# A bias product widened from 32 to 128 rows, and new issue orders on four engines

### What does this kernel compute?

```python
x = x + attn0(layernorm(x))   # 16 query heads, 4 key/value heads of 64, LoRA of rank 8, rotary positions
x = x + experts0(layernorm(x))
x = x + attn1(layernorm(x))   # 16 heads of 8
x = x + experts1(layernorm(x))  # 32 experts of 64 in 8 groups, best 4 groups, best 4 experts, one shared expert

def experts0(x):              # 8 experts, hidden size 512, best 2 of 8 by a router with a language term
    ...
    h = gelu(einsum('bsd,edh->bseh', x, w1) + b1)
    expert_out = einsum('bseh,ehd->bsed', h, w2) + b2
    sel = take_along_axis(expert_out, top_i[..., None], axis=2)
    return (top_p[..., None] * sel).sum(axis=2)
```

### Which lines change?

`cwT0` becomes the whole 128x256 tile that the second expert layer uses later as `cwT1`. VectorE sets it to zero once at the start, the copies of the turned weights write its rows 0 to 31, and the bias product takes all 128 rows of it and of `b2_0` (whose rows 8 and up are zero, by a memset that was there before). The form of instruction with 32 contracted rows is gone. Beside this the four order strings are written anew; the sets of pieces are the same, only their places differ. The diff is cut to the parts of the orders with the ends of the layers, and the rest whole.

```diff
--- before.py
+++ after.py
@@ -81,52 +81,52 @@
...
 TENSOR_ORDER = (
-    "foldw xT0 foldw*2 roped*2 foldw roped*2 foldo*2 values roped scores roped scores foldo*2 roped scores xT0 "
...
-    "up0*2 down0*2 up0 fill1 up0 fill1 max1 up0 down0 max1 down0 max1*2 down0 max1 up0 max1 down0 max1 again1 "
-    "max1 up0*2 max1 down0 up0 down0 max1*2 down0*2 max1 down0*2 exp1 max1*2 exp1 again1 exp1 max1 exp1 again1 "
-    "turn3 exp1*2 max1 qkv1*2 again1 exp1*2 out1 exp1*2 fill1*2 exp1*2 out1 exp1 max1 exp1 out1 exp1 max1 fill1 "
-    "exp1 fill1 max1*2 out1 max1 again1 token1 max1 exp1*2 max1*2 exp1 attn1 max1 exp1 again1 max1 project1 max1 "
-    "exp1 out1 max1 exp1 max1 exp1*2 max1 again1 max1 turn4 out1 exp1 max1 exp1 logits1 exp1 again1 exp1 up1 "
-    "exp1*2 up1 exp1*2 out1 up1 out1 token1 up1 cw1 attn1 up1 project1 up1*4 turn4 up1*2 logits1 up1*2 down1 up1 "
-    "down1 up1 down1*2 up1*3 down1*2 up1*2 down1 up1 cw1 up1*10 down1*3 up1*2 down1 up1 down1*7")
+    "foldw xT0 foldw*2 roped*2 foldw roped*2 foldo*2 values roped foldo scores roped scores foldo roped scores "
...
+    "fill1*2 up0 down0*2 up0 fill1*2 up0 down0 max1 up0 down0 max1 down0 max1 down0 max1 up0 max1 up0 max1 up0 "
+    "max1 up0 again1 max1 down0 max1 again1 max1 down0 max1 down0*3 max1 down0 exp1 again1 exp1 max1*2 exp1*2 "
+    "turn3 max1 exp1*2 max1 qkv1 exp1 qkv1 again1 exp1*2 out1 exp1*2 fill1*2 exp1 out1 max1 exp1*2 fill1 out1 "
+    "max1 exp1*2 fill1 max1*2 out1 max1 again1 token1 max1*2 exp1*2 max1 attn1 exp1*2 max1 again1 max1 project1 "
+    "max1 exp1*2 max1 out1 max1 exp1 again1 exp1 max1*2 turn4 exp1 out1 max1 exp1 logits1 exp1*2 again1 up1 "
+    "exp1*2 up1 exp1*2 out1*2 up1 token1 up1 cw1 attn1 up1 project1 up1*3 down1 up1 turn4 up1*2 logits1 up1*4 "
+    "down1*2 up1 down1*2 up1*2 down1 up1*2 down1 up1 cw1 up1*4 down1 up1*5 down1 up1 down1 up1*3 down1*8")
...
 SCALAR_ORDER = (
-    "exp1*2 out1 exp1*2 fill1 exp1 fill1 exp1 out1 exp1 alone1 out1 exp1*3 fill1*2 out1 again1 alone1 exp1*3 "
-    "again1 exp1 out1 exp1*4 again1 exp1*3 gate1 again1 exp1 out1 exp1*4 out1 up1 out1 up1*11 gate1 up1*22")
...
+    "exp1*2 alone1 fill1 out1 exp1*2 fill1 out1 again1 alone1 exp1*3 again1 exp1*2 out1 exp1*2 again1 exp1*4 "
+    "gate1 again1 exp1*3 out1 exp1*2 out1 up1 out1 up1*11 gate1 up1*22")
...
 VECTOR_ORDER = (
-    "probT side0 inv side0*7 probT side0*2 probT*2 side0*10 side1*3 side0 side1 side0 side1*4 side0 down0 side1*2 "
-    "down0 side1 down0 side1 low1 side1*5 down0 side1 low1 side1*5 down0 low1 down0 side1 low1 down0 side1*5 "
-    "down0 side0*9 side1 side0 side1 down0*2 max1 down0 side0 max1*5 down0 max1 down0 max1*3 down0*2 max1*2 down0 "
-    "side1*3 max1*2 side1 max1 side1*2 max1 side1*5 alone1 max1*4 alone1 max1 side0 max1 side0 max1*2 side0 "
...
+    "inv side0*3 probT side0*2 probT side0*2 probT side0*11 side1*2 side0 side1*3 low1 side1*2 side0 side1 down0 "
+    "side1*2 down0 side1*2 down0 side1*5 down0 side1 low1 side1*10 down0*2 side1 low1 down0*2 side0*4 side1 "
+    "side0*3 side1 side0*3 down0*2 max1 down0 max1 down0 max1*3 down0 max1*4 down0 max1 low1 down0 max1*2 down0 "
+    "side1*3 max1 side1 max1 side1*2 max1*2 side1*4 side0 alone1 side1 max1*4 alone1 max1 side0 max1 side0 max1*2 "
...
 POOL_ORDER = (
-    "low1*2 low low1*2 high low root0 scale low1*2 scale low1 clear1 root1 pads1 padv1 pads1 low1 root0 rows1*2 "
-    "clear1 padv1 root1 rows1*2 root0 root1")
...
+    "scale low1*2 root0 low scale low1 pads1 load1 low1 pads1 clear1 low1*2 scale padv1 root1 root0 rows1*2 padv1 "
+    "clear1 root1 rows1*2 root0 root1")
...
@@ -243,8 +243,8 @@
         top8, topi, topf = sb("top8", [P, 2, T, 8]), sb("topi", [P, 2, T, 8], U32), sb("topf", [P, 2, T, 8])
         cw0 = sb("cw0", [P, NS, T, PAD1])
         cw1 = sb("cw1", [P, T, P])
-        cwT0 = probs[0:PAD1, 15 * S:16 * S]
         cwT1 = sb("cwT1", [P, S])
+        cwT0 = cwT1
 
 
         qkv1 = v_area[:, 0:T * 3 * D].rearrange("p (t c) -> p t c", t=T)
@@ -748,7 +748,7 @@
 
                         pe.wait_ge(added0, 2)
                     for t in range(T):
-                        mm = pe.matmul(bank[6][:, t * D:(t + 1) * D], cwT0[:, t * P:(t + 1) * P], b2_0[0:PAD1, :],
+                        mm = pe.matmul(bank[6][:, t * D:(t + 1) * D], cwT0[:, t * P:(t + 1) * P], b2_0[:, :],
                                        start=True, stop=True)
                     mm.then_inc(biases0_psum, 1)
 
@@ -1355,6 +1355,7 @@
                     dve.memset(lora_w[n], 0.0).then_inc(lora_zeroed, 1)
                 own = Chain(dve, dve_own)
                 link, step, after = own.link, own.step, own.after
+                step(dve.memset(cwT0[:, :], 0.0))
 
                 def norm(s, src):
 
@@ -1579,7 +1580,7 @@
 
                 def copy_cwT0(s):
                     dve.wait_ge(cwT0_psum, s + 1)
-                    dve.tensor_copy(cwT0[:, :], bank[7 - s][0:PAD1, 0:S]).then_inc(cwT0_ready, 1)
+                    dve.tensor_copy(cwT0[0:PAD1, :], bank[7 - s][0:PAD1, 0:S]).then_inc(cwT0_ready, 1)
                     yield
 
                 def norm_third(s):
```

More of the change, by code:

```diff
@@ L83 @@
 TENSOR_ORDER = (
-    "foldw xT0 foldw*2 roped*2 foldw roped*2 foldo*2 values roped scores roped scores foldo*2 roped scores xT0 "
-    "turnp roped scores turnp roped turnp*2 roped scores turnp roped outs turnp roped scores turnp values turnp "
-    "scores roped scores turnp roped turnp outs turnp*2 roped scores turnp roped scores turnp roped turnp outs "
-    "turnp roped scores*2 turnp*2 roped turnp outs turnp roped turnp*2 scores*2 project0*2 scores turnp*2 outs "
[10 rows of a table removed]
-SCALAR_ORDER = (
[L100 to L103, removed]
[3 rows of a table removed]
@@ L108 @@
-VECTOR_ORDER = (
[L109 to L114, removed]
[8 rows of a table removed]
@@ L124 @@
-POOL_ORDER = (
-    "root0 loww*3 sum high loww root1 low load0 sum high low sum*2 high*2 scale low*2 foldo sum high sum low "
-    "foldo scale sum high low high sum low high sum high sum low low1 low scale high sum low1 high low low1 sum "
-    "scale high sum low*2 high sum low1*3 high low*2 low1 sum scale sum low1 high low load1 low1 sum scale high "
-    "low1*2 low low1*2 high low root0 scale low1*2 scale low1 clear1 root1 pads1 padv1 pads1 low1 root0 rows1*2 "
-    "clear1 padv1 root1 rows1*2 root0 root1")
+    "foldw xT0 foldw*2 roped*2 foldw roped*2 foldo*2 values roped foldo scores roped scores foldo roped scores "
@@ new lines @@
+    "xT0 turnp*2 roped scores roped turnp*2 roped scores turnp roped outs scores turnp*2 roped scores turnp "
+    "values turnp*2 roped scores turnp roped outs scores turnp roped turnp*2 roped scores turnp roped turnp outs "
+    "turnp roped scores*2 turnp roped turnp outs turnp roped turnp*2 scores*2 project0*2 scores turnp*2 outs "
[10 rows of a table added]
+SCALAR_ORDER = (
+    "highw*2 ropek highw*2 high*2 foldo high values exps*2 scale*2 exps*2 foldo scale*2 exps*2 scale exps*2 scale "
+    "exps scale*2 exps scale exps scale values exps scale pair scale exps*3 scale*2 exps*2 scale*2 pair scale "
+    "exps*3 pair scale*2 exps scale exps scale*2 exps*2 pair exps scale exps scale*3 exps*2 scale exps scale pair "
[4 rows of a table added]
@@ new lines @@
+VECTOR_ORDER = (
+    "side0*4 sumw side0 rows1 sumw side0 sumw spin*2 side1 sumw spin sum*2 spin low side1 low sum spin side1 low "
+    "max*2 spin inv max side1 inv spin max side1*2 max probT inv*2 spin max probT spin max inv probT spin max "
+    "probT inv probT inv max spin max inv max inv probT*2 spin inv max probT inv max*2 probT spin inv probT*2 "
+    "max*2 inv spin inv*2 max probT spin inv max probT spin probT inv probT max probT spin max inv probT inv*2 "
+    "spin max*4 inv spin probT inv probT*2 spin max*3 probT inv*2 probT side0 inv max inv side0*2 probT side0 "
+    "probT inv max side0 max inv probT*2 max inv probT side0 inv probT side0 max side0 probT side0 inv side0*2 "
[8 rows of a table added]
@@ new lines @@
+POOL_ORDER = (
+    "root0 loww*3 sum high loww root1 low load0 sum*2 high low sum high*2 scale low*2 foldo sum*2 high low high "
+    "low sum foldo scale low1 sum high low sum low1 high low high sum low high scale low sum high low1 sum low1 "
+    "scale sum high low*2 sum high low1*3 high low1 sum scale low sum low high low sum low1*2 high low high low1 "
+    "scale low1*2 root0 low scale low1 pads1 load1 low1 pads1 clear1 low1*2 scale padv1 root1 root0 rows1*2 padv1 "
+    "clear1 root1 rows1*2 root0 root1")
```

### Where does the old version spend its time?

One profiled execution on the slowest core, in us unless ns is written; L12 is line 12 of the kernel. 1 busy time (PEld: TensorE's weight loads), 2 busy tenths in 40 slices (PEclk: granted clock), 3 DMA queues, 4 the chain that ended last, 5 costly groups with the idle time before them and its releaser, 6 DMA issues.

```text
span 228.7 us, 5497 instructions; the slowest of 8 cores (227.5 to 228.7 us)
## 1 busy us (share of the span) xinstructions
PE 220.2 (96%) x1878; PEld 194.8 (85%) x1878; DVE 176.1 (77%) x532; ACT 146.8 (64%) x380; POOL 78.2 (34%) x130
## 2 busy tenths in 40 slices
PE   8989999999999999999999999899999899999995
PEld 6877878778886789999999999876777689998995
DVE  4799998899879956567558185893798998998592
ACT  2548989999889872499535624669757835635320
POOL 5669999999985404100010202101110000000000
PEclk9999999999999999999999999999999999999999
DMA  4999970003591099518400110601000007700960
GB/s 108 264 114 325 337 245 1 0 3 95 159 304 59 12 274 154 125 19 232 146 0 0 49 46 3 185 0 26 23 0 4 3 7 186 183 0 34 217 148 23
DMA packets 7368, 23.53 MB, mean 103 GB/s; under 512 B 1781, under 2 KB 3470, under 8 KB 6574
## 3 DMA queue, kind: packets, MB, share of 16 engines
q1 hardware_dynamic: 6046, 14.90, 25.6%
q0 software_dynamic: 1120, 8.19, 12.9%
q10 hardware_dynamic: 176, 0.09, 0.2%
HBM read 22.07 MB, written 0.33 MB: 98 GB/s over the span
## 4 chain that ended last, share of the span: by engine, by line
PE 73%; DVE 19%; DMA 3%; issue 3%; POOL 0%; ACT 0%; SPq 0%; DVEq 0%; POOLq 0%
PE bank L730 12%; PE bank L547 10%; PE bank L542 7%; PE bank L674 7%; PE bank L544 6%; PE bank L543 6%; PE bank L638 5%; PE bank L928 4%; PE bank L686 3%; PE bank L795 3%; PE bank L559 3%; DMA wqkv<-cw_rows 2%; PE bank L827 2%; PE bank L841 2%; DVE xn L1372 2%
## 5 line engine op out<-in xcount | busy, mean ns | idle before, releaser
L1110 ACT ACTIVATE h_area<-bank,b 128x256 f32<-128x256 f32 x64 | 25.6, 476 | 26.4 <-PE bank L730 19.9
L730 PE MATMUL bank<-w,h_area 128*128 128x128 f32 x256 | 32.4, 275 | 0.0
L1069 ACT ACTIVATE probs<-bank,nmax 128x256 f32<-128x256 f32 x64 | 29.8, 484 | 3.4 <-DVE nmax L1449 2.8
L730 PEld LDWEIGHTS bank<-w,h_area 128*128 128x128 f32 x256 | 30.7, 192 | 0.0
L1155 ACT ACTIVATE k_area<-bank,b 128x256 f32<-128x256 f32 x34 | 15.9, 477 | 19.9 <-PE bank L544 18.8
L1207 POOL TENSOR_TENSOR rstd<-var,minus_half 128x2 f32<-128x2 f32 x8 | 5.6, 703 | 65.6 <-DVE var L1367 65.6
L542 PE MATMUL bank<-xT_l,w_h 128*128 128x256 f32 x88 | 26.2, 298 | 0.3 <-DVE w L1744 0.3
L1076 ACT ACTIVATE probs<-probs,rsums 128x256 f32<-128x256 f32 x56 | 25.2, 519 | 0.9 <-DVE rsums L1460 0.9
L544 PE MATMUL bank<-xT_h,w_h 128*128 128x256 f32 x88 | 24.8, 282 | 0.0
L1127 ACT ACTIVATE probs<-bank 128x512 f32<-128x512 f32 x32 | 18.3, 601 | 5.9 <-PE bank L827 5.7
L1449 DVE TENSOR_REDUCE nmax<-bank 128x2 f32<-128x512 f32 x32 | 21.5, 679 | 0.5 <-PE bank L638 0.2
(11 more groups left out here) (224 smaller groups left out, 576.4 us busy)
## 6 DMA issues: line engine op xcount, KB each, us to landing
w_h<-in_w POOLq DMA_DIRECT2D x1, 2176.0 KB, 11.0
stage<-in_w SPq DMA_DIRECT2D x4, 544.0 KB, 5.0
stage<-in_w SPq DMA_DIRECT2D x4, 512.0 KB, 6.9
w<-in_w SPq DMA_DIRECT2D x1, 2048.0 KB, 19.9
w_0h<-in_w POOLq DMA_DIRECT2D x1, 2048.0 KB, 13.8
w_0l<-cw_rows SPq DMA_DIRECT2D x8, 256.0 KB, 6.1
wqkv<-in_zeros POOLq DMA_DIRECT2D x1, 1536.0 KB, 12.2
wqkv<-cw_rows SPq DMA_DIRECT2D x6, 256.0 KB, 6.3
```

Of the source, the lines that this page charges most:

```text
L730: mm = pe.matmul(bank[4 + ee % 2][:, t * D:(t + 1) * D], hT[:, (ee % 2) * 4 + c, t * P:(t + 1) * P], w2_0[:, 4 * (ee % E0) + c, :], start= ...
L1069: act.activation(prob[:, i % 4, t, :], s_bank(i)[:, t * S:(t + 1) * S], ACT.Exp, bias=nmax[:, i % 4, t:t + 1], accum_out=psums[:, i % 4, t ...
L1110: act.activation(hT[:, c % 8, :], bank[n % 2][:, c % 2 * S:(c % 2 + 1) * S], ACT.Gelu, bias=b1_0[:, c % C0:c % C0 + 1]).then_inc(hid0_read ...
```

### How fast was the old version?

| | before |
|---|---|
| time, median of 3 runs | 230.61 us |
| time of the profiled execution | 230.51 us |
| its span on the slowest core | 228.7 us |
| TensorE busy | 220.2 us (96%) |
| VectorE busy | 176.1 us (77%) |
| ScalarE busy | 146.8 us (64%) |
| GpSimd busy | 78.2 us (34%) |
| spans of the 8 cores | 227.5 to 228.7 us |
| granted TensorE clock | 1.00 on all cores |
| chain that ended last | TensorE 73%, VectorE 19%, DMA 3%, issue 3% |

### Did it help?

About level: a run takes 0.36% less time than it did.

The changed kernel takes 229.95 us (median of 9 runs, 229.76 to 230.38); before takes 230.81 us in the runs beside it. The ratio is 0.9964 with an interval of 0.9951 to 0.9977: 0.8 us gained, between 0.5 and 1.1 us. The profiled execution spans 226.5 to 228.5 us on its eight cores (mean 227.4), before 227.5 to 228.7 us (mean 228.2).

A forecast was written before the change was run, and what follows sets the result against it. TensorE was taken to bound the kernel (busy 220.2 of 228.7 us), so only its idle gaps could change: 230.6 - 0.05 (form) - 0.6 (gaps) + 0.3 (given back), about 230.3 us, range 229.4 to 231.3 us.

The forecast's parts named there:

- The form: Bias product's eight 32-row records, 296 ns against 275 ns with 128 rows, pipelined: 0.0 to 0.1 us gained.
- The orders: TensorE's idle gaps: 0.6 us gained of 3.74 us, 0.3 us given back where in-order queues meet waits placed differently.
- a score product between the projections: Stretch from 147 us: one more score product covers TensorE's wait for the second sequence's serial chain, mostly on VectorE.
- The memset: New 128x256 memset on VectorE before the first normalization, where VectorE waits for the input: 0.0 us.
- The way to the other side: VectorE chains, gaps from 147 and 177 us: one 0.6 to 0.7 us delay each, about 231.5 us; slower 0.29.

The follow-up runs named there:

- the one with the old start: The changed kernel with the orders of before up to TensorE's first `outs`, then the new orders without what is done: ratio 1.021 (1.0189 to 1.0232).

### Why was the prediction right in its time and wrong in its cause?

The measured 229.95 us lie in the range of 229.4 to 231.3 us, and faster was the likeliest direction. The cause given for it was wrong.

The main cause is the form of the bias product. TensorE pays 0.3 to 0.4 us to go from 128-row into 32-row products and back, and the kernel did so twice: 0.7 us with the old orders and 0.75 us with the new, most of the 0.8 us gained. Eight more products with 32 rows made the kernel 3.14 us slower than eight more with 128 rows, on cores that kept the full clock (undisturbed cores). The change of form alone gave a ratio of 0.9967 at an equal clock. The new orders alone left undisturbed cores at 228.22 us, against 228.18 us before and 227.36 us with both.

**The form, counted as 0.0 to 0.1 us: wrong, this step failed.** I compared the durations of records, 296 ns with 32 rows and 275 ns with 128, and took even the difference as hidden, since the products are pipelined. A record's duration doesn't contain what its neighbours lose. The price stood in the trace of before as distances between starts. At the second bias product the eight records ahead of it took 0.98 us from their first start to its own, where the kernel with only the form changed takes 0.89 us, and its own four took 0.64 us instead of 0.45. Its first weight load also started with its matmul and not ahead of it. The Trainium skill states the rule in "TensorEngine Tiling (Array Packing)", section "Tiling Modes": "Mode switching requires drain". The traces agree that a switch costs time, 0.3 to 0.4 us there and back. The page "TensorE: Matmul & The Clock Gate" of the Trainium skill, section "Why this matters for your kernels", has a single product with 32 contracted rows take the same time as one with 128. The records agree (270 to 275 ns for most of either; the first of each 32-row product lasts 372 ns, which made the mean 296 ns). A stream of 128-row products with one of 32 rows in it doesn't.

**The orders, counted as 0.3 us net (0.6 gained at TensorE's gaps, 0.3 given back): the net came out near, the terms did not, and that is luck.** Where both kernels had the same mean clock, the new orders alone were 0.25 us faster (229.79 against 230.04 us), and undisturbed cores show no gain (228.22 against 228.18 us), so they are worth 0.0 to 0.3 us. In the four stretches from which I took the 0.6 us (16 to 24, 74 to 92, 147 to 156 and 177 to 185 us), TensorE's idle time fell by 0.15 us, from 3.72 to 3.57 us in the mean of the cores. From 147 to 156 us I expected the wait to be covered by a score product between the projections; there it rose from 1.25 to 1.51 us. Won was instead 0.55 us at the start, which I had left apart: the same products from 8 to 30 us took 21.0 us where they took 21.6 us. Behind 30 us the orders won 1.6 us in four stretches and lost 1.7 us in four others.

**The memset, counted as 0.0 us: nearly right.** Setting the tile to zero takes 0.27 us and ends at 3.02 us. On a core whose input landed late the first norm started at 3.44 us all the same; on one whose input was there it started at 3.02 us, right behind the memset, so at most 0.27 us are lost on the cores that are ahead anyway.

**The way to the other side, a step of one chain held up on VectorE, put at 231.5 us:** by its own terms (no gap covered, two delays of 0.6 to 0.7 us) it comes to about 231.85 us. Something like it happened, and not where I looked: on one core of the eight TensorE idled 1.1 us more than on the others between 24 and 60 us, and that core ended last, at 228.5 us against a mean of 227.4 us. Which step held it up was not followed. Three of the four other traces with the new orders throughout show such a core or two, with 0.7 to 1.1 us more; the 16 cores traced with the old orders show none.

### What carries over to other kernels?

Before a small product is cut to its real number of rows, look at the form of its neighbours: going over to one product of 32 rows in a stream of 128-row products and back cost 0.4 us here, more than the 0.22 us of the product itself, and rows of zeros took that cost away. Read such costs from the starts of records and of weight loads, not from durations or busy shares: TensorE counted as busy through all of it. And when an order is found anew, judge it stretch by stretch, between points with the same work behind them: here about 2 us were won in five stretches, and most of them were lost again in four others.

### What did the runs show of the hardware?

In the experiments the granted clock stood at its higher level (2.4 GHz, 1.00 in the records) but for some microseconds, mostly between 90 and 125 us, in which the records show 0.81 of it, on some cores and in most executions. In none of the traces had TensorE idled in the 10 us before it fell to this level. The two cores of a pair (0 and 1, 2 and 3, and so on) had it together. Windows of a core in the run with the form alone (bounds and length, busy us of TensorE, weight loads, VectorE, ScalarE and GpSimd, granted clock, DMA share, GB/s):

```profile
108.00:111.00 3.00, 3.00 (x27) 3.00 (x27) 1.79 (x4) 1.60 (x5) 0.00 (x0) 0.95 0.41 151
114.00:117.00 3.00, 3.00 (x25) 3.00 (x24) 1.91 (x10) 1.70 (x5) 0.49 (x1) 0.81 0.00 0
117.00:120.00 3.00, 3.00 (x24) 2.97 (x24) 1.45 (x4) 0.19 (x1) 0.20 (x1) 0.81 0.00 0
126.00:129.00 3.00, 3.00 (x29) 3.00 (x28) 1.04 (x4) 1.67 (x4) 1.06 (x2) 1.00 0.31 86
```

Ahead of the last products the lower level (1.2 GHz, 0.50 in the records) shows in one kernel alone, the one with the old start. There TensorE idled 2.4 us at about 38 to 40 us, in the changed kernel on most cores not at all, and the clock then stood at 0.50 for 3.4 or 6.8 us.

In one execution of the changed kernel cores with a mean clock of 0.992 to 0.995 took 228.3 to 229.4 us and those at 1.000 took 226.8 to 228.0 us; in all six of its executions in that set the slowest core was a disturbed one. Kernels with the new orders throughout were hit less (mean clock 0.994 to 0.998, before 0.989 to 0.990), and they stand 0.2 to 0.4% better against before there than at full clock: 0.9970 for the orders alone, whose undisturbed cores are level with before, and 0.9928 instead of 0.9964 for the changed kernel. Why they are hit less was not tested.
